# A two-layer decoder on one core: one program per engine in place of two with a barrier between them, and another order of steps

**Profiler page.** The page is one execution under the profiler, slowest core; times in us unless marked ns, Lnnn a source line. Parts: engine busy times, 40 slices in busy tenths (PEclk is TensorE's granted clock), DMA queues, the critical chain, the costliest instruction groups (busy, mean ns, idle before and its releaser), DMA issues. The chain is left out here.

```text
span 965.0 us, 21225 instructions
## 1 busy us (share of the span) xinstructions
PE 899.9 (93%) x6504; PEld 465.1 (48%) x6504; DVE 781.6 (81%) x2090; ACT 636.2 (66%) x1787; POOL 662.4 (69%) x689
## 2 busy tenths in 40 slices
PE   4899999799999999999999999999769999999978
PEld 2355554344444554555555555545325555555543
DVE  6897887558867899899999999999658877677685
ACT  3788889644555676667766776676524588898561
POOL 5788888777775766766676676666338787675674
PEclk9899998799999999999999999999989997999999
DMA  9899999986555766665556556556526598987665
GB/s 358 177 175 164 180 173 184 177 175 122 97 87 133 126 135 113 120 129 112 124 124 127 107 125 130 112 119 131 110 64 155 132 149 148 152 154 130 116 159 144
DMA packets 384303, 136.32 MB, mean 141 GB/s; under 512 B 369760, under 2 KB 370400, under 8 KB 381792
## 3 DMA queue, kind: packets, MB, share of 16 engines
q1 hardware_dynamic: 384224, 135.39, 70.0%
HBM read 42.01 MB, written 2.10 MB: 46 GB/s over the span
## 5 line engine op out<-in xcount | busy, mean ns | idle before, releaser
L157 PE MATMUL bank<-w_hi,hT 128*128 128x512 f16 (+2 forms) x1024 | 320.0, 374 | 6.4 <-DVE hT L467 2.7
L157 PE MATMUL bank<-w_lo,hT 128*128 128x512 bf16 (+2 forms) x512 | 189.9, 373 | 0.0
L157 PE MATMUL bank<-w_hi,small 128*128 128x512 f16 x512 | 162.8, 379 | 7.8 <-DVE small L1567 7.8
L157 PEld LDWEIGHTS bank<-w_hi,hT 128*128 128x128 f16 (+1 forms) x1024 | 101.1, 100 | 109.9 <-issue 17.0
L1393 POOL TENSOR_TENSOR small<-small,mhalf 128x4 f32<-128x4 f32 x64 | 64.8, 1013 | 128.0 <-DVE small L974 128.0
L661 POOL TENSOR_TENSOR big<-big 128x512 f16<-128x512 f32 x96 | 111.4, 1169 | 27.0 <-DVE big L940 13.8
L1494 ACT ACTIVATE small<-small 128x128 f32<-128x128 f32 x256 | 98.7, 389 | 0.7 <-DVE small L1555 0.7
L157 PE MATMUL bank<-w_lo,small 128*128 128x512 bf16 x256 | 97.0, 379 | 0.0
L157 PE MATMUL bank<-small,big 128*128 128x17 f16 (+2 forms) x960 | 77.5, 213 | 9.4 <-DMA big<-big 6.5
L1409 POOL TENSOR_TENSOR w_lo<-stage,w_hi 128x512 bf16<-128x512 f32 x64 | 84.8, 1324 | 0.4 <-ACT w_hi L1530 0.4
L823 ACT ACTIVATE big<-bank,small 128x128 f32<-128x128 f32 x256 | 72.4, 381 | 17.3 <-DVE small L929 16.7
(11 more groups left out here) (210 smaller groups left out, 2110.0 us busy)
## 6 DMA issues: line engine op xcount, KB each, us to landing
stage<-in_weights SPq DMA_DIRECT2D x16, 1024.0 KB, 6.5
stage<-in_weights SPq DMA_DIRECT2D x64, 256.0 KB, 2.8
big<-big SPq DMA_TRANSPOSE x168, 3.3
small<-in_ctxT SPq DMA_DIRECT2D x2, 1024.0 KB, 12.0
big<-in_ctx SPq DMA_DIRECT2D x2, 1024.0 KB, 5.5
out<-x SPq DMA_DIRECT2D x8, 256.0 KB, 2.5
big<-in_vectors SPq DMA_DIRECT2D x5, 256.0 KB, 11.1
x<-in_x SPq DMA_DIRECT2D x2, 512.0 KB, 7.0
```

The lines of the kernel that those rows point to most:

```text
L157: last = nc.tensor.matmul(out, lhs(a, c), rhs(b, c), start=start and n == 0, stop=stop and n == 3 * chunks - 1)
```

**Starting point.**

| what | before |
|---|---|
| time of three runs, median (lowest to highest) | 960.87 us (960.7 to 962.9) |
| the profiled execution's span | 965.0 us |
| TensorE matmuls busy | 899.9 us (93%), 6504 matmuls |
| VectorE busy | 781.6 us (81%) |
| GpSimd busy | 662.4 us (69%) |
| ScalarE busy | 636.2 us (66%) |
| granted TensorE clock in the slices of the span | 0.7 to 1.0 |

**Computes.**

```python
x = x + _L0_attn_ref(_layernorm(x), ...)         # causal self attention, 32 heads of 16, norms on q and k
x = x + _L0_xattn_ref(_layernorm(x), ctx, ...)   # cross attention, 32 query heads of 128, 8 key/value heads
x = x + _L0_ffn_ref(_layernorm(x), ...)          # experts: base product + gated low-rank shares (8 experts, rank 16)
x = x + _L1_attn_ref(_layernorm(x), ...)         # self attention, 32 query heads, 8 key/value heads of 16
x = x + _L1_xattn_ref(_layernorm(x), ctx, ...)   # cross attention of one wide head on ctx
x = x + _L1_ffn_ref(_layernorm(x), ...)          # product with a matrix of signs
```

**Modification.** Both halves become one block: each engine runs the first half's steps and then the second's, with no meeting between. The experts' list now begins with the last steps of the cross attention (`slot_...`, which come out of `cross_attention` after slot `DRAIN`), mixed with the experts' first steps; `Seam` holds the waits by which the experts know that banks, x and weights are free. The second half allocates no semaphores while old ones are left: it counts on above the total that a used one has reached (`SPENT`, `again`, `Signal.at`). Several buffers move so that they don't overlap those of the drain. The lists of steps of the experts, of the second self attention and of the end are in another order.

```diff
+class Signal:
+    def __init__(self, sem, base=0):
+        self.sem, self.base = sem, base
+    def at(self, count):
+        return self.sem, count + self.base
...
+    def again(self, name):
+        if self.spent:
+            old, total = self.spent.pop()
+            return Signal(self.alive[old].sem, total)
+        return self.sem("late_" + name)
...
-        act.wait_ge(self.chip.staged[buf], self.staged[buf])
+        act.wait_ge(*self.chip.staged[buf].at(self.staged[buf]))
...
 SELF_ORDER, second attention
     "tensor": """
-        +p_turn_4 +scores_6 +scores_7 +++q_0 +++q_1 +pv_1 +++q_2 +pv_2 +++q_3 ++scores_0 ++scores_1 +p_turn_7 +++k_0
-        +pv_3 +++k_1 +++k_2 ++scores_2 out_0 +pv_4 +++k_3 +pv_5 ++p_turn_1 ++scores_3 +pv_6 +pv_7 out_1 ++scores_4
-        out_2 ++scores_5 out_3 ++pv_0
+        +scores_6 +scores_7 +p_turn_4 +++q_0 +pv_1 +++q_1 +++q_2 ++scores_0 ++scores_1 +p_turn_7 +pv_2 +pv_3 +++q_3
+        ++scores_2 out_0 ++scores_3 +pv_4 +pv_5 ++p_turn_1 +++k_0 +++k_1 +pv_6 +pv_7 +++k_2 +++k_3 ++scores_4 out_1
+        ++scores_5 out_2 out_3 ++pv_0
...
-        phl, pT, qs, ks, qT, kT, cq, ck, prob, o, ohl, oT = carve(chip.big[:, LATE:], [
...
+        phl, pT = carve(chip.small, [(4096, F16), (4096, F16)])
+        qs, ks, qT, kT, ck = carve(chip.big[:, LATE:8192], [
...
+DRAIN = 14
+class Seam:
+    def queries_done(self, eng):
+        eng.wait_ge(self.A.full[0], TURNS)
+    def outs_done(self, eng):
+        eng.wait_ge(self.A.full[1], TURNS)
+    def x_whole(self, eng, b):
+        eng.wait_ge(self.A.free[1], TURNS - NB + b + 2)
...
-        slots(NKV // 2 - 1, LAG, n_slots + LAG, n_slots)
+        slots(NKV // 2 - 1, LAG, DRAIN, n_slots)
+        last[name] = lambda what, s: step(what, s, NKV // 2 - 1, (NKV // 2 - 1) * n_slots + s)
...
 SECOND_ORDER
     "tensor": """
-        key_0_0 key_1_0 key_2_0 key_3_0 gates_0_0 gates_1_0 base_0_0 base_1_0 share_turn_0_0 key_4_0 up_0_0 gates_2_0
...
+        slot_scores_0_11 slot_pv_0_8 slot_q_0_14 slot_out_0_8 slot_pv_0_9 slot_scores_0_12 slot_q_0_15 slot_out_0_9
+        slot_pv_0_10 slot_scores_0_13 slot_out_0_10 slot_pv_0_11 slot_scores_0_14 slot_out_0_11 slot_pv_0_12
+        slot_scores_0_15 slot_out_0_12 slot_pv_0_13 slot_out_0_13 slot_pv_0_14 key_0_0 key_1_0 slot_pv_0_15
+        slot_out_0_14 base_0_0 slot_out_0_15 base_1_0 gates_0_0 gates_1_0 key_2_0 key_3_0 share_turn_0_0 key_4_0 up_0_0
...
         if what == "lxk_hi":
             if n == 0:
+                self.seam.queries_done(act)
                 act.wait_ge(chip.staged[0], self.before[0])
...
-def run(chip, build):
-    with chip.begin():
-        programs = build(chip.sem)
-        with chip.nc.Block() as block:
...
+def run(chip, programs):
+    with chip.nc.Block() as block:
...
         chip = Chip(nc, ctx, io)
-        run(chip, lambda sem: first_half(chip, sem))
-        for i in range(2):
-            chip.n_staged[i] += 64 * 2 * (NKV // 2)
-        run(chip, lambda sem: second_half(chip, sem))
+        with chip.begin():
+            first = first_half(chip, chip.sem)
+            run(chip, [first, second_half(chip, chip.again, first.signals)])
```

More of the change, by code:

```diff
@@ L115, in __init__ @@
         self.psum = [ctx.enter_context(nc.psum_tensor(f"bank{i}", [P, 512], F32)) for i in range(8)]
-        self.staged = [ctx.enter_context(nc.semaphore(f"staged{i}")) for i in range(2)]
+        self.staged = [Signal(ctx.enter_context(nc.semaphore(f"staged{i}"))) for i in range(2)]
         self.n_staged = [0, 0]
     def sem(self, name):
-        return self.nc.alloc_semaphore(f"{name}_{self.phase}")
+        signal = Signal(self.nc.alloc_semaphore(name))
+        self.alive[name] = signal
+        return signal
+    def again(self, name):
[3 more added lines that the diff above has]
+        return self.sem("late_" + name)
     def begin(self):
-        self.phase += 1
         return self.nc.cleanup_on_exit()
@@ L129, in load_weight @@
         self.n_staged[buf] += 16
-        eng.dma_start(self.stage[:, buf, :], self.io["weights"][mat]).then_inc(self.staged[buf], 16)
+        eng.dma_start(self.stage[:, buf, :], self.io["weights"][mat]).then_inc(self.staged[buf].sem, 16)
     def rows(self, half, b):
@@ L684, in step @@
                 if begins(b) and n == 0:
-                    pe.wait_ge(opening.background.done, 2 if what == "q" else 4)
-                    pe.wait_ge(opening.wide_lo, NB)
+                    pe.wait_ge(*opening.background.done.at(2 if what == "q" else 4))
+                    pe.wait_ge(*opening.wide_lo.at(NB))
                 if n == 0:
@@ L702, in step @@
                 if n == CH - 1:
-                    last.then_inc({"q": q_done, "k": k_done, "v": v_done}[what], 1)
+                    last.then_inc({"q": q_done, "k": k_done, "v": v_done}[what].sem, 1)
             if what == "scores":
                 if n % 4 == 0:
-                    pe.wait_ge(q_turned[n // 4], b * 16 + 16)
+                    pe.wait_ge(*q_turned[n // 4].at(b * 16 + 16))
                     if first or n == 0:
-                        pe.wait_ge(k_turned[n // 4], b * 16 + 16)
+                        pe.wait_ge(*k_turned[n // 4].at(b * 16 + 16))
                 if isinstance(b, int) and b == 0 and n == 0:
-                    pe.wait_ge(prepared, setups)
+                    pe.wait_ge(*prepared.at(setups))
                 after(pe, exped, b * NG + (n + 1 - len(S)))
@@ L743, in step @@
                                    lambda half, c: v_aug[half][:, kv * 17:(kv + 1) * 17], 1)
-                last.then_inc(pv_done, 1)
+                last.then_inc(pv_done.sem, 1)
             if what == "p_turn":
-                pe.wait_ge(exped, b * NG + (n + 1))
+                pe.wait_ge(*exped.at(b * NG + (n + 1)))
                 bank_free(pe, n, b)
@@ L772, in step @@
                 if n == CH - 1:
-                    last.then_inc(out_done, 1)
+                    last.then_inc(out_done.sem, 1)
         return schedule(nc.tensor, "tensor", step)
@@ L971, in rms_stats @@
                                               op0=ALU.mult, op1=ALU.add, accum_out=ss[:, i:i + 1])
-    last.then_inc(chain, 1)
-    dve.wait_ge(chain, k + 1)
+    last.then_inc(chain.sem, 1)
+    dve.wait_ge(*chain.at(k + 1))
     return nc.vector.tensor_scalar(eps_out, ss, 1.0 / P, EPS, ALU.mult, ALU.add)
@@ L1281, with __init__, query_bank_free, out_bank_free @@
 LAG = 6
+DRAIN = 14
+TURNS = 2 * NB * (NKV // 2)
+class Seam:
+    def __init__(self, last, A, S, O, q_lo):
+        self.last, self.A, self.S, self.O, self.q_lo = last, A, S, O, q_lo
+    def queries_done(self, eng):
+        eng.wait_ge(*self.A.full[0].at(TURNS))
+    def outs_done(self, eng):
+        eng.wait_ge(*self.A.full[1].at(TURNS))
+    def query_bank_free(self, eng):
+        eng.wait_ge(*self.A.free[0].at(TURNS + 1))
+    def out_bank_free(self, eng):
+        eng.wait_ge(*self.A.free[1].at(TURNS + 1))
+    def x_whole(self, eng, b):
+        eng.wait_ge(*self.A.free[1].at(TURNS - NB + b + 2))
+    def score_bank_free(self, eng, i):
+        eng.wait_ge(*self.S.free[i].at(TURNS // 2 + 1))
+    def value_bank_free(self, eng, i):
+        eng.wait_ge(*self.O.free[i].at(TURNS // 2 + 1))
 def cross_attention(chip, sem, layer, even, odd):
@@ L1300, in cross_attention @@
     PARTS = NB // 2
+    last = {}
     def turned(t, s):
@@ L1341, in schedule @@
             for ready in keys.v_ready:
-                eng.wait_ge(ready, NB)
-            eng.wait_ge(keys.x_done, 2 * CH)
+                eng.wait_ge(*ready.at(NB))
+            eng.wait_ge(*keys.x_done.at(2 * CH))
         if name == "scalar":
-            eng.wait_ge(chip.staged[1], base[1])
+            eng.wait_ge(*chip.staged[1].at(base[1]))
         with eng.Fori(0, NKV // 2 - 1) as gg:
             slots(gg, LAG, n_slots + LAG, n_slots + LAG)
-        slots(NKV // 2 - 1, LAG, n_slots + LAG, n_slots)
+        slots(NKV // 2 - 1, LAG, DRAIN, n_slots)
+        last[name] = lambda what, s: step(what, s, NKV // 2 - 1, (NKV // 2 - 1) * n_slots + s)
     def again(s, gg):
@@ L1575, in vector @@
         schedule(nc.vector, "vector", layer_step, keys_step, step)
-    return Program(sync, gpsimd, tensor, scalar, vector)
+    return Program(sync, gpsimd, tensor, scalar, vector, Seam(last, A, S, O, q_lo))
 class Program:
@@ L1585, in __init__, with _ @@
         self.signals = signals
-def run(chip, build):
-    with chip.begin():
-        programs = build(chip.sem)
-        with chip.nc.Block() as block:
-            @block.sync
-            def _(sp):
-                for p in programs:
-                    p.sync(sp)
-            @block.gpsimd
-            def _(pool):
-                for p in programs:
-                    p.gpsimd(pool)
-            @block.tensor
-            def _(pe):
-                for p in programs:
-                    p.tensor(pe)
-            @block.scalar
-            def _(act):
-                for p in programs:
-                    p.scalar(act)
-            @block.vector
```

(88 more changed lines are left out.)

1178 lines of the change are left out of this document (611 added, 567 removed), and 3 rows, old and new, of the table SPENT.

**Effect.** Faster: a run takes 1.1% less time than it did.

| what | before | after |
|---|---|---|
| median of five runs (lowest to highest) | 962.68 us (960.7 to 963.01) | 953.61 us (948.86 to 956.0) |
| ratio of the runs | | 0.9892 (95% interval 0.9869 to 0.9915) |
| the profiled execution's span | 965.0 us | 947.1 us |
| TensorE matmuls busy | 899.9 us | 890.9 us |

The changed kernel is faster by 1.1%, some 10 us (8 to 13 by the interval). The two profiled executions lie further apart, 17.9 us: that of after was the fastest of its five runs, and that of before, 965.0 us, is longer than any of its five. So the traces are compared stretch by stretch, and a difference to the trace of before may be a few microseconds too large.

A forecast was written before the change was run, and what follows sets the result against it. TensorE bounds the kernel almost everywhere, so its idle time can be won: 6.2 us gap, about 1.5 slow matmuls, 2.5 before and 1 after make 11 us, later orders nothing; predicted 950 us, range 943 to 957.

The forecast's parts named there:

- The gap and the slow matmuls: Between cross attention and experts: 6.2 us idle between 710 and 720 go, plus slow matmuls, 0.59 and about 1.5 us.
- The drain and what follows: Around the gap: 2.5 of 7.8 us idle won in the 25 us before 710, 1 of 2.0 us after 720.
- All this lies on the path: Seam's whole 11 us reaches the end, since TensorE is busy almost throughout once the experts run (28.0 of 30 us).
- The new later orders: nothing: Second attention and end: aim at 5.1 and 6.2 us idle, given nothing, as lists may lose as much as gain.
- the preparation: Before the experts: ScalarE's turning and GpSimd's low half start once the last query products are done; 6.2 us idle goes.
- The counted semaphores: Waits counting on used semaphores: an added offset costs nothing if folded into the constant.
- The prediction's way to slower: Offset operation at every loop wait, 2 us waits in each of eight batches: 16 us against 11, 966 us; slower 0.04.

**Why the prediction was right in its time, and what it had wrong.**

**The main cause.** The kernel is 1.1% faster because TensorE no longer stands still between the cross attention and the experts: it has two key products and a base product, prepared early by the other engines, inside the drain of the cross attention, that is, between its last steps. With the same block, the same semaphores and the same lists, but all drain steps ahead of the experts' steps, the kernel took 969.7 us and 1.0080 of the time before, against 0.9892: 1.9%, about 18 us, hang on the mixing once the lists are laid for it. In the traces the stretch from the first cross attention sum to the last expert sum ("the seam") fell from 478.2 to 465.1 us, and TensorE's idle time from 685 to 750 us from 15.9 to 4.0.

The mixing alone is not the whole of it. From the old orders step by step, as ratios to the time before: one block, drain first, 1.0057; drain mixed, 1.0003; the experts' new order as well, 0.9960; the new orders of the second attention and the end as well, 0.9892. The intervals of neighbours don't overlap. With the old orders the mixing brings 0.5%, a gain that only makes good what the one block had lost.

**The gap and the slow matmuls: right.** The prediction had 6.2 us of idle time between 710 and 720 us go and 1.5 us of slow matmuls with it. Idle time there is now 0.7 us and the granted clock 1.00 in place of 0.66. In the changed kernel only one of the two base products stands between drain steps; the second follows the last output product.

**The drain and what follows: smaller than in the traces.** Of 7.8 us of idle time in the 25 us from 685 us the prediction took 2.5; 4.7 went (3.0 are left). Of 2.0 us after 720 it took 1.0; 1.7 went. With the idle time as it was measured, 5.5, 4.7 and 1.7 us, and the 1.5 us of slow matmuls the sum is 13.4 us where the prediction had 11, and the stretch fell by 13.1. But the timed gain is 9 to 10 us, and the trace of before is of a long execution (965.0 us, longer than each of its five timed runs), so some 3 us of the 13.1 need not be the change; whether these two terms were too small stays open by that much. The prediction's 950 us lies 3.6 under the measured median, 953.61 us, and within the range of the five runs.

**"All this lies on the path": wrong as it was argued.** The prediction let the whole gain of the seam reach the end, as TensorE is busy almost throughout behind it. It did not reach it by itself. With the mixed seam alone and the old orders behind it the kernel took 963.1 us, 1.0003 of before, although its seam was 8.2 us shorter in the trace: 4.3 us were lost again behind it, and the rest is within what the trace of before may be too long. That 950 us was met in spite of this is luck in part, as the next step shows.

**"The new later orders: nothing": right in the sum, wrong in the reason.** Both kernels spend 174.7 and 174.6 us behind the last expert sum. But that is a loss and a gain that cancel, where the prediction gave the lists nothing because a list may lose as much as it gains. In six runs with the joined program and the old later orders this part took 177.9 to 180.2 us. With the changed kernel's own seam and only the old later orders it was 0.9960 of before against 0.9892, so in the joined program the new lists are worth 0.7%, 6 to 7 us. What costs there is something that the prediction did not see: the joined program gives one product (the second `g` product, made for the last cross attention in the midst of the second attention) a further wait, for VectorE to have taken the turned probabilities of batch 6, and with the old lists TensorE stood still at it for 4.7 us and then ran 5.4 us at a clock of 0.50. With the product moved four steps later the kernels were 0.7 to 2.3 us faster, no single one clear of the noise, because the idle time came back at the scores, behind ScalarE's exponentials. That the wait takes the filler away is shown; whether the moved buffers add to the loss was not tried.

**The experts' own order: missed.** The prediction counted no gain or loss for it. In one block it costs where the drain isn't mixed (seam 481.9 us with the new one against 476.3 and 476.1 with the old), in part since GpSimd's norms stand ahead of the key matrix in it (TensorE idle for 6.5 us ahead of the first key product against 3.0), and pays where it is (466.8 and 464.8 against 470.0 and 470.5 us, and 0.9960 against 1.0003 in the time).

**The barrier itself.** The block's end was worth 1.9 us of the seam with the old orders, which is within the scatter of 2.0 us, and 3.4 us with the new ones, one trace each. With the barrier alone removed, and all drain steps ahead, the kernel was slower, 1.0057, and its trace shows the loss behind the seam (179.3 us against 174.7). The prediction was right to price the preparation and not the meeting.

**The counted semaphores: no cost seen, not tested alone.** The prediction's way to slower was a further operation at each wait in the loops and 16 us more in all. Nothing of that size is there. But the second half alone counts on above an old total, so its loops would have to show a small cost, and no run changed the counting by itself. The first sum of the cross attention, at 302.8 to 307.6 us in the nine traces of joined programs and at 307.6 us in that of before, lies in the half that still counts from nothing.

TensorE takes its steps in the order of its list: in the run with the stall of 4.7 us it started nothing behind the waiting product, though with the product moved behind them the next scores started after 1.94 us. The Trainium skill, "PSUM — Partial Sum Buffer", section "Engine vs sequencer instructions", says that matmuls start and complete in program order; the trace agrees.

**What to carry to other kernels.**

A barrier between two phases cost less here by its meeting (1.9 and 3.4 us of a stretch) than by the pipeline that empties ahead of it and fills behind it (15.9 us of idle time); taking it away brought nothing until work of the next phase stood inside the drain, on the engine that is the bottleneck. Shared banks and buffers then bring new waits into steps far behind, and each such wait can take a filler away: look for them in the trace of the new program, and lay its lists anew before it is judged. Compare single steps of such a change only with the rest held, since here each half of it alone gave nothing or a loss (1.0003 of the time with the seam alone, 1.0114 with the orders alone).

**What the runs showed of the hardware.**

After TensorE stood still for 3.0 us behind a thin drain, in the run with only the barrier taken away, its first matmul took 0.59 us, where it is 0.38 at full clock; the granted clock of the 3.3 us from 713.7 was 0.57. After 4.7 us in the middle of dense work it ran at a granted clock of 0.50 for 5.4 us, the 1.2 GHz level: matmuls of 512 columns start 0.43 us apart (875.02, 875.45) where they start 0.21 apart at full clock (709.35 and 709.56 in the changed kernel). By estimate from these two spacings, the 5.4 us at half clock are 2.7 us more than the same matmuls would take at full clock.

The Trainium skill, "TensorE: Matmul & The Clock Gate", section "Wait — 56ns, not 53.3ns?", has 426.7 and 215.7 ns for 512 columns at the two levels; the trace agrees with both.

Executions of one kernel differ by up to 1% (before: 957.2 to 966.8 us in 23 runs on one chip), and much of that is there before the change acts: the first sum of the cross attention scatters over 4.8 us. A pair of traces alone would have put the gain at 18 us.
